# Key stage of an attention layer on eight cores: the token-major modulated input computed by GpSimd from rows broadcast by DMA, in place of a TensorE turn and a ScalarE copy

## Time and profile before

| | before |
|---|---|
| time, median of 3 runs | 664.53 us (664.01 to 664.69) |
| the profiled execution, its own time | 664.34 us |
| its span, slowest core (core 6) | 662.6 us |
| PE busy | 576.6 us, 87% |
| DVE busy | 522.9 us, 79% |
| ACT busy | 382.3 us, 58% |
| POOL (GpSimd) busy | 480.2 us, 72% |
| mean granted TensorE clock, slowest core | 0.921 |

### The profile page before, as it was taken

The page is one execution under the profiler, slowest core; times in us unless marked ns, Lnnn a source line. Parts: engine busy times, 40 slices in busy tenths (PEclk is TensorE's granted clock), DMA queues, the critical chain, the costliest instruction groups (busy, mean ns, idle before and its releaser), DMA issues. The chain is left out here.

```text
span 662.6 us, 12498 instructions; the slowest of 8 cores (660.7 to 662.6 us)
## 1 busy us (share of the span) xinstructions
PE 576.6 (87%) x3964; PEld 450.2 (68%) x3964; DVE 522.9 (79%) x1467; ACT 382.3 (58%) x753; POOL 480.2 (72%) x604
## 2 busy tenths in 40 slices
PE   5999999999999899999999999957888887737577
PEld 5765655656565688777888877757877786315567
DVE  3777877777776889888888888853999997589964
ACT  3585576767665465566556566638998842123331
POOL 3357767676664889999999998973899985357760
PEclk9999999999999799999999999989999998555656
DMA  7300000000002111112151111010011110000000
GB/s 218 95 2 1 2 0 2 2 0 1 2 0 67 36 32 37 33 33 65 39 172 33 33 33 47 19 49 0 17 49 49 49 49 1 0 1 1 6 5 9
DMA packets 15041, 21.37 MB, mean 32 GB/s; under 512 B 2384, under 2 KB 9600, under 8 KB 14848
## 3 DMA queue, kind: packets, MB, share of 16 engines
q1 hardware_dynamic: 14976, 20.58, 10.7%
HBM read 20.12 MB, written 0.39 MB: 31 GB/s over the span
## 5 line engine op out<-in xcount | busy, mean ns | idle before, releaser
L1092 POOL TENSOR_TENSOR qry_weigh<-qry_qf,qry_ksb 128x512 f32<-128x512 f32 x64 | 94.2, 1472 | 0.7 <-issue 0.5
L1141 ACT ACTIVATE qry_qf<-qry_qf 128x512 f32<-128x512 f32 x64 | 40.2, 628 | 86.0 <-DVE qry_qf L1018 86.0
L537 POOL TENSOR_TENSOR key_half<-key_sq 128x256 f32<-128x256 f32 x64 | 47.0, 734 | 58.3 <-ACT key_sq L782 58.3
L1253 PEld LDWEIGHTS mid_O<-w_G,qry_qnT 128*128 128x128 f32 x512 | 61.5, 191 | 5.6 <-ACT qry_qnT L1166 3.2
L1096 POOL TENSOR_TENSOR qry_wsum<-qry_weigh 128x256 f32<-128x256 f32 x64 | 60.7, 949 | 5.0
L1253 PE MATMUL mid_O<-w_G,qry_qnT 128*128 128x128 f32 x512 | 62.9, 276 | 1.6 <-ACT qry_qnT L1166 1.5
L673 PE MATMUL mid_E<-key_arg,w_h 128*128 128x512 f32 x128 | 60.0, 592 | 0.0
L1084 POOL TENSOR_TENSOR qry_shift<-qry_sq 128x256 f32<-128x256 f32 x64 | 48.6, 760 | 14.8 <-ACT qry_sq L1135 14.8
L380 DVE TENSOR_REDUCE key_rmax<-mid_D 128x1 f32<-128x512 f32 x64 | 43.8, 684 | 18.5 <-PE mid_D L91 18.5
L1030 DVE SCALAR_TENSOR_TENSOR qry_qn<-qry_qf,qry_den 128x1024 f32<-128x1024 f32 x32 | 50.7, 1584 | 1.1
L397 DVE TENSOR_TENSOR key_arg<-mid_D,key_diag 128x512 f32<-128x512 f32 x64 | 44.2, 691 | 2.2
(11 more groups left out here) (309 smaller groups left out, 1746.3 us busy)
## 6 DMA issues: line engine op xcount, KB each, us to landing
qry_ksb<-ks_rows SPq DMA_DIRECT2D x16, 512.0 KB, 4.4
ffn_rows<-mod_rows SPq DMA_DIRECT2D x16, 256.0 KB, 3.2
w_wq<-in_L_ffn_w_q SPq DMA_DIRECT2D x1, 1024.0 KB, 11.1
w_x<-in_L_attn_x SPq DMA_DIRECT2D x1, 768.0 KB, 11.0
w_G<-in_L_attn_Wk SPq DMA_DIRECT2D x1, 512.0 KB, 4.5
w_G<-in_L_attn_Wq SPq DMA_DIRECT2D x1, 512.0 KB, 6.1
w_G<-in_L_attn_Wv SPq DMA_DIRECT2D x1, 512.0 KB, 10.4
w_G<-in_L_attn_Wo SPq DMA_DIRECT2D x1, 512.0 KB, 11.9
```

The source lines that it names most:

```text
L537: nc.gpsimd.tensor_tensor(half[:, u, :, :], heads[:, :, 0:DH // 2], heads[:, :, DH // 2:DH], ADD).then_inc(sq_halved, 1)
L1092: nc.gpsimd.tensor_tensor(weigh[:, cols], qf[:, n % 3, cols], ksb[:, b % 2, cols], MUL).then_inc(weighed, 1)
L1253: last = nc.tensor.matmul(pO[:, 0, 0:D], qnT[:, p, :], kv[:, b, p, :], start=(p == 0), stop=(p == PAIRS - 1))
```

```diff
--- before.py
+++ after.py
@@ -157,7 +157,7 @@
     )
 
 
-def key_stage(nc, w, tiles, banks, t, io):
+def key_stage(nc, w, tiles, banks, t, io, h_rows):
 
 
     st6, mv, rs, ve, nb, nm, hT, sq, half, diag, arg, kfs, ksr, rmax, bmax, cmax, ncmax = (
...
@@ -203,6 +203,15 @@
     ln2 = corner(3, DFF + 2 * D + 5 * BATCH, [P, 2])
     gt = w["G"][:, SPARE - 4, 0:8 * BATCH].rearrange("p (a b c) -> p a b c", a=2, b=4)
     raw = corner(4, 8 * BATCH, [P, 6, BATCH])
+    rowm = corner(4, 14 * BATCH, [BATCH, 2, D])
+
+    EARLY = 4
+
+    def rows_of(b):
+
+        first = w["G"][:, SPARE - 4, 14 * BATCH + 2 * D:14 * BATCH + 6 * D]
+        home = first if b < EARLY else w["G"][:, BATCH - 1, 0:4 * D]
+        return home.rearrange("p (q v d) -> p q v d", q=2, d=D)[:, b % 2, :, :]
 
     def opening(name):
 
@@ -214,10 +223,12 @@
     proj_turned, proj_kept, vec, mod_made, mod_raw, mod_kept = (
         opening(n) for n in ("proj_turned", "proj_kept", "vec", "mod_made", "mod_raw", "mod_kept"))
     bias_moved, bias_made = opening("bias_moved"), opening("bias_made")
+    rows_loaded = [opening(f"rows_loaded{i}") for i in range(2)]
     grouped, high_ready, wk_first, wk_split, kept_dve, kept_act = (opening(n) for n in ("grouped", "high_ready", "wk_first", "wk_split", "kept_dve", "kept_act"))
     x, mod, ident = w["x"], w["mod"], w["ident"]
 
     sums_row = pG[0][:, 0:SEQ]
+    mod_row = pG[0][0:BATCH, SEQ:2 * SEQ]
     w["rows_sem"] = opening("rows_stored")
 
     max_row, max_all = pS[0:1, 0, :], pS[:, 1, 0:1]
@@ -294,6 +305,17 @@
             (w["ln1"][:, 0:1], io["ln1_g"].rearrange("(d a) -> d a", a=1)),
         ):
             sp.dma_start(dst, src, allow_slow_non_contiguous=True).then_inc(loaded_ffn, 16)
+        def load_rows(b):
+
+            wait_free(sp, h_ready, b)
+            sp.dma_start(rows_of(b).rearrange("p v d -> p (v d)"),
+                         h_rows[b:b + 1, :].broadcast_to([P, 2 * D])).then_inc(rows_loaded[b % 2], 16)
+
+        sp.wait_ge(mod_raw, 3)
+        sp.dma_start(h_rows, rowm.rearrange("b v d -> b (v d)")).then_inc(rows_loaded[0], 16)
+        sp.wait_ge(rows_loaded[0], 16)
+        for b in range(2):
+            load_rows(b)
         for sem, count in ((loaded_c, 48), (loaded_wk, 16), (loaded_mod, 16), (loaded_wq, 32), (loaded_wvo, 32), (loaded_ffn, 128),
                            (loaded_x[0], 16), (loaded_x[1], 16), (loaded_x[2], 16)):
             sp.wait_ge(sem, count)
@@ -307,7 +329,11 @@
             sp.dma_start(rows, ksr[0:P:LOW, :]).then_inc(w["rows_sem"], 16)
 
         for b in range(BATCH - 1):
+            if b + 2 < BATCH:
+                load_rows(b + 2)
             store_row(sp, b)
+        for i in range(2):
+            sp.wait_ge(rows_loaded[i], 16 * (BATCH // 2 + 1 - i))
 
         def last_row(sp):
             store_row(sp, BATCH - 1)
@@ -344,6 +370,9 @@
         def later_modulation():
 
             dve.wait_ge(mod_made, 2)
+            V.tensor_copy(rowm[:, 0, :], mod_row[:, 0:D]).then_inc(mod_raw, 1)
+            V.tensor_scalar(rowm[:, 1, :], mod_row[:, D:2 * D], 1.0, None, ADD).then_inc(mod_raw, 1)
+            dve.wait_ge(mod_made, 3)
             V.tensor_copy(raw[:, 2:6, :].rearrange("p s b -> p (s b)"), pG[0][:, 2 * BATCH:6 * BATCH]).then_inc(mod_raw, 1)
 
         def gates(piece):
@@ -525,6 +554,26 @@
             pool.wait_ge(rstd, 2 * b + 2)
             nc.gpsimd.tensor_tensor(nb[:, q, :], nm[:, q, :], rs[:, q, :], MUL).then_inc(centred, 1)
 
+        def modulate(b, q):
+
+            if not inside(b, BATCH):
+                return
+            pool.wait_ge(xT_ready, b + 1)
+            pool.wait_ge(rows_loaded[q], 16 * (b // 2 + 2 - q))
+            nc.gpsimd.tensor_tensor(h[:, b, :, :], xn[:, b, :, :], bc(rows_of(b)[:, 1, :], 1, JT), MUL).then_inc(h_scaled, 1)
+            pool.wait_ge(h_scaled, b + 1)
+            nc.gpsimd.tensor_tensor(h[:, b, :, :], h[:, b, :, :], bc(rows_of(b)[:, 0, :], 1, JT), ADD).then_inc(h_ready, 1)
+
+        def add_tokens(b, q, part):
+
+            if not inside(b, BATCH):
+                return
+            pool.wait_ge(kf_ready, (b + 1) * JT)
+            cols = slice(part * HM // 2, (part + 1) * HM // 2)
+            if b >= 1:
+                pool.wait_ge(ks_ready, b)
+            nc.gpsimd.tensor_tensor(kfs[:, cols], arg[:, q, 0, cols], arg[:, q, 1, cols], ADD).then_inc(kfs_ready, 1)
+
         def body(it, par, pair):
             def halve(j, u):
 
@@ -537,16 +586,11 @@
                     nc.gpsimd.tensor_tensor(half[:, u, :, :], heads[:, :, 0:DH // 2], heads[:, :, DH // 2:DH], ADD).then_inc(sq_halved, 1)
 
             halve(0, 0)
+            modulate(it - 2, par)
             halve(0, 1)
+            add_tokens(it - 3, 1 - par, 0)
             halve(1, 0)
-            b, q = it - 3, 1 - par
-            if inside(b, BATCH):
-                pool.wait_ge(kf_ready, (b + 1) * JT)
-                for part in range(2):
-                    cols = slice(part * HM // 2, (part + 1) * HM // 2)
-                    if b >= 1:
-                        pool.wait_ge(ks_ready, b)
-                    nc.gpsimd.tensor_tensor(kfs[:, cols], arg[:, q, 0, cols], arg[:, q, 1, cols], ADD).then_inc(kfs_ready, 1)
+            add_tokens(it - 3, 1 - par, 1)
             if 1 <= it - 1 < BATCH:
                 split_h(it - 1, 1 - par)
             halve(1, 1)
@@ -582,7 +626,7 @@
             k = groups.index(s)
             if n == "q" and kind == "T":
                 if s == "qT1":
-                    pe.wait_ge(mod_raw, 1)
+                    pe.wait_ge(mod_raw, 3)
             if s == "vT0":
                 pe.wait_ge(loaded_wvo, 32)
             if k >= groups.index("qT0") + 2:
@@ -618,18 +662,11 @@
 
         def turn_x(b):
 
-            wait_free(pe, h_ready, b, depth=1)
+            wait_free(pe, hT_ready, b, per=2, depth=1)
             for i in range(JT):
                 pe.wait_ge(xn_ready, b * JT + i + 1)
                 last = nc.tensor.transpose(pT[:, 0, i * P:(i + 1) * P], xn[:, b, i, :], ident[:])
             last.then_inc(xT_ready, 1)
-
-        def turn_h(b, q):
-
-            pe.wait_ge(hT_ready, 2 * b + 2)
-            for j in range(JT):
-                last = nc.tensor.transpose(pT[:, 1, j * P:(j + 1) * P], hT[:, q, j * P:(j + 1) * P], ident[:])
-            last.then_inc(h_back, 1)
 
         def project(b, j, u, keys):
 
@@ -689,6 +726,7 @@
                 project(b, 0, 0, True)
             if b == 0:
                 pe.wait_ge(mod_kept, 2)
+                nc.tensor.matmul(mod_row, cs[:, 3, :], wmod[:, 0:2 * D], start=True, stop=True).then_inc(mod_made, 1)
                 modulations(range(2, 6))
                 group("qT0")
             if inside(before, BATCH):
@@ -735,8 +773,6 @@
                 add_keys(before)
             if b == 0:
                 group("vO0")
-            if inside(after, BATCH):
-                turn_h(after, 1 - par)
             if b == 0:
                 for s in ("vO1", "vO2", "vO3"):
                     group(s)
@@ -754,7 +790,6 @@
         group("kP0")
         turn_x(0)
         group("kP1")
-        turn_h(0, 0)
 
         for it in range(2, BATCH + 2):
             body(it, it % 2, it // 2)
@@ -803,21 +838,12 @@
             if b == 0:
                 act.wait_ge(mod_kept, 2)
             act.wait_ge(xT_ready, b + 1)
-            wait_free(act, h_back, b)
             wait_free(act, h_split, b)
             for dst, total in ((hT[:, q, :], w["hsum"][:, b:b + 1]), (w["hT"][0][:, b, :], None)):
                 nc.scalar.activation(dst, pT[:, 0, :], ACT.Identity, bias=mod[:, b, SA:SA + 1],
                                      scale=mod[:, b, CA1:CA1 + 1], accum_out=total).then_inc(hT_ready, 1)
 
-        def keep_h(b):
-
-            act.wait_ge(h_back, b + 1)
-            nc.scalar.activation(h[:, b, :, :], pT[:, 1, :].rearrange("p (j d) -> p j d", j=JT), ACT.Copy).then_inc(h_ready, 1)
-
         def body(it, par, pair):
-            b = it - 2
-            if inside(b, BATCH):
-                keep_h(b)
             for j in range(JT):
                 if inside(it - 2, BATCH):
                     square(it - 2, 0, j)
...
...
```

More of the change, by code:

```diff
@@ L173, in key_stage @@
     agg, centred = t.sem("agg"), t.sem("centred")
-    xn_ready, xT_ready, hT_ready, h_back, h_ready = (t.sem(n) for n in ("xn_ready", "xT_ready", "hT_ready", "h_back", "h_ready"))
+    xn_ready, xT_ready, hT_ready, h_scaled, h_ready = (t.sem(n) for n in ("xn_ready", "xT_ready", "hT_ready", "h_scaled", "h_ready"))
     kfs_ready = t.sem("kfs_ready")
@@ L1650, in ffn_stage, with attention_phase @@
     return dict(sync=sync, load_rows=load_rows, vector=vector, gpsimd=gpsimd, scalar=scalar, tensor=tensor, loaded=loaded)
-def attention_phase(nc, w, tiles, io, ks_rows, mod_rows):
+def attention_phase(nc, w, tiles, io, ks_rows, mod_rows, h_rows):
     with ExitStack() as ctx:
@@ L1658, in attention_phase @@
                  for n in ("K", "D0", "D1", "E0", "E1", "S", "O")}
```

(5 more changed lines are left out.)

## The result

| | before | after |
|---|---|---|
| time, median of 11 runs | 664.41 us (663.18 to 666.07) | 667.77 us (666.19 to 671.25) |
| after divided by before | | 1.0059, 95% interval 1.0043 to 1.0076 |
| span, slowest core of the profile | 662.6 us | 666.0 us (core 4) |
| POOL busy, slowest core | 480.2 us | 501.4 us |

The account below looks back on a forecast made before the run. The prediction took TensorE to set the pace of the steady key stage, busy 10.82 of 10.96 us a batch. From 664.5 us, -6.6 steady and +6.2 opening gave -0.4, so 664.2 us was predicted, range 660.5 to 668.5.

Parts of the forecast that it names:

- the opening cost of 6.2 us: Opening: batch 0's second half sum waits for the stored and reloaded rows, plus 6.2 us.
- the forecast of the wait: Opening, batch 0: VectorE's reduction from 23.59 to near 30.3 us, 6.7 us later, about 0.5 won back.
- The arrival of the rows: Opening: store issued at about 22.3 us takes 1.7 to 2.5, broadcast load 3.0 to 3.2; GpSimd has rows near 27.8.
- The steady gain: Key stage: 0.47 us less in each of 14 steady batches from TensorE's removed turn and earlier key_cmax, 6.6 us.
- splitting the sum: Key stage: splitting the token sum lets GpSimd reach the fourth half sum about 1 us earlier.
- GpSimd's added work: Key stage: two more operations, 1.5 us a batch on 7.42 busy, nearly all hidden in GpSimd's idle time.
- The rival that ended at 668 us: Later rows, half sums delayed in batches with Wq's low parts, steady gain only 0.3 us; chance of slower 0.32.

## Why the prediction was wrong, and which parts were right

The prediction was 664.2 us, no change, as -6.6 us in fourteen steady batches and +6.2 us in the opening. The kernel took 667.77 us against 664.41, a ratio of 1.0059 (1.0043 to 1.0076): slower. It lies in the stated range of 660.5 to 668.5, but the sign was missed. In what follows the opening is the time up to the first key sums, that is to VectorE's first copy of a batch's key sums (`key_ksr`).

**The main cause of the loss.** Batch 0's token-major input now waits for rows that are stored to DRAM behind the last weight load and broadcast back. GpSimd stands still for them, its second half sum comes late, VectorE waits for that (6.83 us on the slowest core, core 4), and TensorE stands idle for 6.32 us and comes back at half clock. With batch 0 alone given back to TensorE and ScalarE the kernel took 660.12 us instead of 667.77, ratio 0.9932 to before.

**The step that failed: the opening cost of 6.2 us was too small.** The mean core lost 8.3 us in the opening, and the latest core 10.5 (54.67 against 44.22 us). The prediction priced only the wait, with every engine at its old speed behind it, and put the clock at nothing. In the changed kernel the granted clock was 0.50 after the gap, on core 4 from about 31 to 45 us with TensorE busy in all of the last 12 us. From batch 0's second reduction, which ends the wait, to the first key sums the eight cores took 19.3 to 23.0 us, 21.3 on the mean. With 13 extra matmuls that kept TensorE at work in the gap, the four cores whose clock then stayed full took 19.0 us on the mean. The half clock cost the difference: 2.3 us on the mean core, and 4.3 us on core 4 by a comparison with one of those cores. Without it the mean core would have lost about 6.0 us by these numbers (an estimate), near the 6.2 forecast.

That this near agreement holds is in part luck, because two sizes in the forecast of the wait were off in opposite directions. The reduction of batch 0 came 7.8 us later on the mean core and not 6.7: it ran at 30.6 us, near the 30.3 forecast, but the 23.59 us taken for it before was that of the latest core, and the mean was 22.8. Against that, 1.8 us and not 0.5 were won back behind it where the clock was full (19.0 us to the first key sums, where the mean was 20.8 before; 0.6 us of this are falls of the clock that three cores had already before the change).

The time is that of the slowest core, and the late cores set it: core 4 ended its key stage at 210.85 us, the slowest core before the change at 207.76, which is 3.1 of the 3.4 us.

**The arrival of the rows was nearly right.** About 27.8 us was forecast for the end of the load; GpSimd's first multiplication began between 26.7 and 29.7 us on the eight cores, 28.4 on the mean. Both transfers took longer than priced: the store 2.6 to 3.3 us to landing where 1.7 to 2.5 was taken, the broadcast load 2.8 to 4.3 us where 3.0 to 3.2 was taken.

**The steady gain was right in its sum by luck, and wrong in its make-up.** 6.6 us were forecast, and from the first to the last key sum the kernel gained 7.2. The forecast took 0.47 us in every batch and put it down mostly to TensorE's removed turn. In an ordinary batch the gain was 0.38 us (10.96 to 10.58), and 4.0 us of the 7.2 came from three batches with extra work on Wq and W1, which the forecast counted like the others and in which its rival feared a loss: core 0 took 37.45 us for them before and 33.49 after. Giving the turn away brought nothing by itself. With all of the change but the split of GpSimd's token sum the kernel took 678.03 us, with 10.95 us a batch, and TensorE spent a part of the freed time waiting for VectorE's maximum (1.5 us of matmul waits in five batches, none before). The split alone, with the turn left in place, gave 657.73 us, ratio 0.9894 (0.9873 to 0.9914), and 10.75 us a batch. Only on top of it is the moved work worth something, 0.17 us in an ordinary batch and 158.93 to 156.64 us from first to last key sum, and that is far less than its opening costs. That splitting the sum brings GpSimd to its fourth half sum about 1 us earlier was forecast and came true (1.2 us, counted from the third: 3.85 to 2.62 us).

**GpSimd's added work was hidden, as forecast,** in an ordinary batch: 8.80 us busy in 10.57 us, with its idle time for squares down from 12.8 to 2.8 us in four batches. Without the split it was hidden there too, but cost 0.6 us in the three batches with extra work.

**The rival that ended at 668 us came out near the measured time for another reason.** It had the rows still later and the batches with extra work slower; the rows were 0.6 us late, and those batches became faster.

**What stays open.** Keeping TensorE at work in the gap lowered the median by only 1.0 us, to 666.73, since four of its eight cores lost the clock some microseconds later. A version whose clock stays full on all cores was not run, so the kernel's time without the clock's fall is inferred from single cores. The part of the span behind the last key sum was 453.4 to 454.8 us before and 451.7 to 457.7 after. The code there did not change, and these differences between cores are not explained, though they move spans by as much as the loss itself: core 0 ended its key stage early, at 207.59 us, and had a span of 665.3 us, and core 6, at 207.02 us, one of 658.7.

## What to carry to other kernels

Before an engine's work is taken off, follow the loop that closes its wait: TensorE was busy in 10.82 of 10.96 us, yet handing its turn to GpSimd without the split of the token sum left the batch at 10.95 us, while moving one GpSimd operation, with no work saved, gave 1%. A value that takes a way through DRAM in the opening stops engines that never touch it; price it by the idle time it leaves on TensorE and by the half clock behind that, on the unluckiest core and not on the mean. If one batch cannot get its data in time, leave that batch on the old way; and compare with the smallest part of the change: even with batch 0 left on the old way the kernel took 660.12 us, and the split alone 657.73.

## What the runs showed of the hardware

The clock falls core by core in one and the same program. With GpSimd's token sum split and nothing else changed, core 5 had a clock of 0.50 from 30 to 34 us while the seven others had 1.00, and its first key sums came at 45.34 us against 41.42 to 42.55 on the others. Two windows of that run, core 4 and then core 5:

```profile
30.00:34.00 4.00, 4.00 (x28) 3.20 (x27) 2.35 (x7) 2.73 (x5) 1.17 (x3) 1.00 0.00 0
```
```profile
30.00:34.00 4.00, 4.00 (x21) 3.03 (x19) 1.61 (x3) 1.39 (x3) 0.55 (x3) 0.50 0.00 0
```

TensorE was busy in 3.60 and 3.61 of the 4 us ahead of it on these two cores, so the busy share in the record does not tell which one falls.

A tiny operation of VectorE can last as long as a large one of GpSimd beside it. Before the change, core 6:

```profile
80.15 1.30 POOL L559 TENSOR_TENSOR w_w1s_low<-w_G,w_w1s_high 128x512 fp32r<-128x512 f32 x1
80.19 1.28 DVE L367 TENSOR_SCALAR w_mod<-w_G 128x16 f32<-128x16 f32 x1
...
81.39 0.76 POOL L537 TENSOR_TENSOR key_half<-key_sq 128x256 f32<-128x256 f32 x1
81.39 0.79 DVE L368 TENSOR_SCALAR w_mod<-w_G 128x16 f32<-128x16 f32 x1
...
82.09 0.16 DVE L369 TENSOR_SCALAR w_mod<-w_G 128x16 f32<-128x16 f32 x1
```

The same form takes 0.79 us beside a GpSimd operation of 0.76 us, and 0.16 us when that one is as good as over. The Trainium skill, "GPSIMD Engine Reference", section "8. Key points", says that GpSimd shares its SBUF interfaces with VectorE and contends with some of VectorE's forms; these rows fit that, but no run isolated it.
